# The inverse root of the first norm ahead of the multiplications of h in the last batch, and unread products in two idle stretches of the drain

## What was changed

In steps 57 to 62 `r1_inverse` is called ahead of `h_quantised` on GpSimd; in all other steps the order stays. On TensorE a helper `unused_products` makes n products of 128x256 whose result nobody reads. Eighteen of them stand at the end of the down product of tile 60, ahead of the signal that this product is done, and write the free half of its PSUM bank. Eighteen more stand in the drain between the transposes of h of tile 62 and the down product of that tile, behind a wait for the first part of the last tile's h.

```diff
@@ down(i)
-                    pe.matmul(ps_y[:, 0:D], ht_h[:, FC - 1, :], wd_l[:, FC - 1, :], start=False, stop=True)\
-                        .then_inc(y_done, 1)
+                    mm = pe.matmul(ps_y[:, 0:D], ht_h[:, FC - 1, :], wd_l[:, FC - 1, :], start=False, stop=True)
+                    if i == LAST_TILE - 3:
+                        mm = unused_products(ps_y[:, D:2 * D], 18)
+                    mm.then_inc(y_done, 1)
+
+            def unused_products(dst, n):
+
+                for _ in range(n):
+                    mm = pe.matmul(dst, wd_h[:, 0, 0:P], wd_h[:, 1, :], start=True, stop=True)
+                return mm
@@ the drain on TensorE
             h_transposes(last - 1, 0)
             h_transposes(last - 1, 1)
+            pe.wait_ge(last_h_done, 1)
+            unused_products(ps_g[:, 1, D:2 * D], 18)
             down(last - 1)
@@ the last branch of the step on GpSimd
                     r1_variance(prev)
-                    h_quantised(dn)
-                    r1_inverse(prev)
+                    if s // NT == NB - 1:
+                        r1_inverse(prev)
+                        h_quantised(dn)
+                    else:
+                        h_quantised(dn)
+                        r1_inverse(prev)
                 decay_half(now, 0)
                 decay_half(now, 1)
```

## The program it belongs to

```python
Q = _xpos(X @ W_Q); K = _xpos(X @ W_K, downscale=True); V = X @ W_V
p_attn = jax.nn.softmax(jnp.einsum('bqd,bkd->bqk', Q, K), axis=-1) * D[None, :, :]
x = _layernorm(X + jnp.einsum('bqk,bkv->bqv', p_attn, V))
...
h = silu(fp4_linear(x, w_gate)) * fp4_linear(x, w_up)      # 704 wide
out = _layernorm(x + fp4_linear(h, w_down))
```

## The kernel as it stood

| What | Value |
|---|---|
| time, median of 3 | 1050.21 us (1047.21 to 1051.68) |
| the profiled execution: its own time, its span | 1049.24 us, 1047.1 us |
| busy over the span: PE, DVE, ACT, POOL | 96%, 84%, 55%, 72% |
| share of the chain that ended last: PE, DVE, issue, POOL | 84%, 6%, 4%, 3% |
| one step of the last batch (h multiplications at 947.44, 961.15, 974.85) | 13.70 us |
| TensorE busy and granted clock, 960 to 976 us | 15.91 of 16 us, 1.00 |
| the same, 1016 to 1020 us | 2.60 of 4 us, 1.00 |
| the same, 1020 to 1024 us | 2.43 of 4 us, 0.84 |
| the same, 1024 to 1028 us | 4.00 of 4 us, 0.74 |
| the same, 1032 to 1036 us | 1.25 of 4 us, 1.00 |
| the same, 1036 to 1040 us | 3.48 of 4 us, 0.57 |
| 128x256 products of the down product that starts at 1035.11 | start 0.12 us apart up to 1036.28, 0.21 us apart after it |

### One profiled run, no edit

How to read it: one execution, slowest core, us unless ns; L and a number is a source line. 1 busy time by engine, 2 the same in 40 slices (tenths; PEclk the granted TensorE clock), 3 DMA queues, 4 the chain that set the end, 5 groups by cost and what they waited for, 6 DMA issues and landing times.

```text
span 1047.1 us, 20119 instructions
## 1 busy us (share of the span) xinstructions
PE 1007.6 (96%) x6756; PEld 941.3 (90%) x6756; DVE 883.3 (84%) x1751; ACT 573.5 (55%) x1385; POOL 754.9 (72%) x973
## 2 busy tenths in 40 slices
PE   5799999999999999999999999999999999999986
PEld 4688999999989999999999999999999999999975
DVE  7978888788888888888788888888889888888886
ACT  2554556455556555556555555645555565565543
POOL 5866878677677876869767687867768787766653
PEclk9899999999999999999999999999999999999998
DMA  8020102101111101201011010210111110000000
GB/s 298 1 71 12 61 12 81 36 17 61 34 59 41 61 11 42 81 12 61 22 51 61 22 56 16 81 37 16 61 35 58 41 62 11 22 21 22 21 16 21
DMA packets 28245, 47.23 MB, mean 45 GB/s; under 512 B 2800, under 2 KB 21488, under 8 KB 26224
## 3 DMA queue, kind: packets, MB, share of 16 engines
q1 hardware_dynamic: 27056, 44.64, 13.0%
q10 hardware_dynamic: 1088, 1.31, 0.4%
HBM read 37.55 MB, written 8.39 MB: 44 GB/s over the span
## 4 chain that ended last, share of the span: by engine, by line
PE 84%; DVE 6%; issue 4%; POOL 3%; DMA 2%; ACT 1%; SPq 0%; POOLq 0%; ACTq 0%; DVEq 0%
PE ps_g L465 11%; PE ps_g L466 11%; PE ps_g L467 11%; PE ps_oy L465 8%; PE ps_t L474 8%; PE ps_oy L467 8%; PE ps_oy L466 8%; PE ps_s L465 5%; PE ps_s L467 5%; PE ps_s L466 5%; PE ps_oy L474 1%; DMA out<-yout 1%; POOL h L1731 1%; DMA xin<-x_t 1%; PE ps_oy L606 1%
## 5 line engine op out<-in xcount | busy, mean ns | idle before, releaser
L1731 POOL TENSOR_TENSOR h<-h,hsc 128x704 f32<-128x704 f32 x252 | 200.0, 815 | 139.4 <-DVE h L1331 107.9
L465 PE MATMUL ps_g<-wgu_h,xqt_h 128*128 128x352 f32 x504 | 170.9, 339 | 3.3 <-issue 2.9
L1823 POOL TENSOR_TENSOR prob<-prob,decay_t 128x512 f32<-128x512 f32 x128 | 162.8, 1292 | 1.0 <-ACT prob L915 1.0
L466 PE MATMUL ps_g<-wgu_l,xqt_h 128*128 128x352 f32 x504 | 162.9, 323 | 0.0
L467 PE MATMUL ps_g<-wgu_h,xqt_l 128*128 128x352 f32 x504 | 162.9, 323 | 0.0
L465 PE MATMUL ps_oy<-v_h,pt_h 128*128 128x256 f32 x512 | 149.5, 292 | 1.7 <-DVE first_down L1235 1.1
L467 PE MATMUL ps_oy<-v_h,pt_l 128*128 128x256 f32 x512 | 144.6, 282 | 0.0
L466 PE MATMUL ps_oy<-v_l,pt_h 128*128 128x256 f32 x512 | 144.6, 282 | 0.0
L915 ACT ACTIVATE prob<-ps_s,nmax 128x1024 f32<-128x1024 f32 x64 | 71.3, 1114 | 83.7 <-DVE nmax L1380 83.7
L465 PE MATMUL ps_s<-k_h,q_h 128*128 128x512 f32 x256 | 106.5, 416 | 5.9 <-POOL q_l L1707 5.9
L1291 DVE SCALAR_TENSOR_TENSOR th<-th,ps_g 128x352 f32<-128x352 f32 x125 | 65.1, 521 | 51.7 <-ACT th L864 50.3
(11 more groups left out here) (247 smaller groups left out, 3037.1 us busy)
## 6 DMA issues: line engine op xcount, KB each, us to landing
rope_t<-rope SPq DMA_DIRECT2D x15, 1024.0 KB, 5.1
xres<-x SPq DMA_DIRECT2D x64, 128.0 KB, 2.0
out<-yout SPq DMA_DIRECT2D x63, 128.0 KB, 1.7
xin<-x_t SPq DMA_DIRECT2D x15, 512.0 KB, 3.8
first_rope<-rope SPq DMA_DIRECT2D x2, 512.0 KB, 9.9
decay_t<-decay SPq DMA_DIRECT2D x1, 960.0 KB, 14.4
first_down<-w_down SPq DMA_DIRECT2D x1, 704.0 KB, 12.5
first_gate_up<-w_gate SPq DMA_DIRECT2D x2, 256.0 KB, 6.2
```

The source lines that it names most:

```text
L465: pe.matmul(dst, a_h, b_h, start=(start and i == 0), stop=False)
L466: pe.matmul(dst, a_h, b_l, start=False, stop=False)
L1731: return tt(blocks(dst), blocks(src), sc[:, which, at:at + n].unsqueeze(2).to_broadcast([P, n, QB]), ALU.mult)
L1823: tt(prob[:, keys], prob[:, keys], decay_t[:, lo:lo + CW], ALU.mult).then_inc(decayed, 1)
```

## Forecast, written ahead of the run

The prediction took TensorE, busy 15.91 of 16 us, to bound the kernel in the last batch. Gains of 0.4 + 1.4 + 0.6 = 2.4 us led to 1047.9 us, range 1045.3 to 1050.4.

## On the chip

| | before | after |
|---|---|---|
| time, median of 20 runs | 1048.19 us (1045.44 to 1051.68) | 1045.12 us (1043.97 to 1048.84) |
| the profiled execution: its own time, its span | 1049.24 us, 1047.1 us | 1044.37 us, 1042.3 us |

A forecast was written before the change was run, and what follows sets the result against it.

The forecast's parts named there:

- The new order: GpSimd, last batch: inverse root before h removes TensorE's 0.35 us pause; net 0.05 to 0.1 us a step, 0.4 together.
- The first filling: TensorE's first drain gap: clock kept, ten last gate and up products cost 0.17 instead of 0.32 us; 1.4 us gained.
- The second filling: TensorE's second drain gap: eight products 0.12 instead of 0.21 us apart; GpSimd's h and second norm then limit; 0.6 us left.
- The slower way: Unread products take 3.8 instead of 2.2 us, overrun both gaps by 1.1 us: 1053.6 us; chance of over 0.5% slower 0.03.

## Afterwards

### Why the prediction was right in sum, and what its terms missed

The main cause of the measured gain is that the two fillings (18 unread products in each of two idle stretches of TensorE) together keep TensorE's clock at 1.00 for as long as it has work in the drain. With both fillings and the old order the kernel reached the ratio of the whole change, 0.9976 (0.9966 to 0.9987), and from the h multiplication of tile 60 to the end it took 47.30 us against 48.85 before. Inside the traces that is two thirds of the gain; the other third, 0.76 us, is the new order's. The forecast was 2.4 us less, and the ratio says 2.5 us (1.6 to 3.5). The measured median of 1045.12 us lies 2.8 us below the 1047.9 forecast, and 0.2 us under the range's lower end of 1045.3. Of the 2.8 us, 2.0 come from the starting point: the median before, 1050.21 us of three runs, was 1048.19 over twenty. The ratio on the old median gives 1047.7, inside the range.

- **The new order, forecast at 0.4 us.** The mechanism was right: VectorE's norm no longer waits 1.14 us for the inverse root, TensorE's pause of 0.35 us ahead of the transposes of prob is gone, and the later h costs TensorE about 0.17 us (in one step, the first transpose of h starts 0.21 us behind the product ahead of it and not 0.12, and the next product 0.66 us behind that and not 0.58), where 0.2 was forecast. From landmark to landmark the two traces differ by 0.31 us in step 57, by nothing in the next, and by 0.10 to 0.13 in the four behind it, where 0.05 to 0.1 a step was forecast; why step 57 gains most is not shown. The term was too small: 0.58 to 0.77 us by the four traces with the new order, 0.76 in the profiled execution of after. With the order alone the ratio was 0.9988 (0.9977 to 0.9999). With both fillings there the timed runs show nothing more from it (0.9976 with and without), but 0.76 us is 0.07%, less than intervals of 0.1% to either side can tell.
- **The first filling, forecast at 1.4 us.** It fit its gap as forecast, with 0.55 us left ahead of the next work, and ten products of 384 columns start 0.17 us apart and not 0.32. From tile 60's h to the down product of tile 62 the two traces differ by 1.51 us, close to the forecast. But the term was sized from one execution. In two other executions without this filling the same distance was 0.91 and 0.80 us longer than the filled 35.35, because the half-clock stretch had begun while TensorE was still idle. That the trace of after is set beside the one with the most slow products, so that the forecast came close, is luck.
- **The second filling, forecast at 0.6 us.** This is the step that failed between the two profiled executions. It did raise the clock over tile 62's down product, but between the profiled executions only 0.07 us was left from the start of that product to the end. The prediction named GpSimd and the second norm as the next limits and overlooked the output buffer: ScalarE's mean for that norm writes the buffer that the store of the tile before still reads, and waits 0.57 us for it. With a buffer of its own for that tile the same stretch fell from 11.92 to 11.49 us. This size, too, changes with the execution: without the second filling the stretch took 11.99 us before, 12.51 with the new order alone, 12.54 with the first filling alone and 14.40 with the own buffer, and with it 11.92 to 11.96 (11.49 with the own buffer). Against 12.51 and 12.54 the filling is worth the forecast 0.6 us; against the one execution from which it was sized, in which the low clock began only at the tenth of that down product's 17 products, it is worth almost nothing.
- **The slower way** (the products run at the lower clock and overrun the gaps) did not come: 18 products took 2.32 to 2.40 us in gaps of 2.7, in all traces at 1.00.

The sum agreed with the ratio because two terms missed in opposite directions, which is luck: the traces of before and after give 0.76 + 1.51 + 0.07 = 2.34 us where 0.4 + 1.4 + 0.6 = 2.4 was forecast. What stays open is the sum of the parts in the timed runs: alone, the first filling gave 0.9998 (0.9988 to 1.0008) and the second 1.0006 (0.9993 to 1.0019), yet both together 0.9976. Inside the traces, from the h multiplication of step 57 to the end, they gave 0.97 and 0.73 us alone (0.71 of the 0.73 ahead of the second filling, by where the low clock fell) and 1.51 together, so no such jump is seen there. Two explanations are possible, and neither is shown. An execution in which one gap is still open can lose much at it, as the 14.40 us show. And the part ahead of step 57, which scattered by 3.5 us, may run differently in different kernels: it was short (912.8 to 913.0 us) in all three traces with both fillings, 914.8 and 915.9 us long in those with one filling alone, but short too (912.4) in the one with the new order alone.

### What to carry to other kernels

Work that nobody reads can pay when it fills an idle stretch of TensorE that a low clock follows, provided that it surely ends before the real work is ready. It should be judged with all such gaps filled: here each filling alone showed nothing in the timed runs. Size the cost of a low clock from several executions, since where it falls differs: here one filling was worth 0.03, 0.59 or 2.91 us by the execution it was set beside. Compare distances between landmarks rather than spans: here the spans said 4.8 us, of which 2.46 lay ahead of the change. When a stretch is made faster, look also for the store that still reads the buffer to be rewritten.

### What the hardware showed that was not expected

The granted clock fell behind a TensorE gap of 2.7 us in all seven such gaps that were left open in the eight traces, but at different places: at about 1022.7 us for a gap that had begun at 1018.6 in the trace of before, and at 1017.6 for one that had begun at 1015.2 in that with the new order alone. The Trainium skill, "TensorE: Matmul & The Clock Gate", section "What's actually happening", tells that one kernel shows different numbers of slow products at its start in different runs. The traces show the same in the middle of the work: the last gate and up product had ten, four and three slow products (0.32 us apart and not 0.17) in the three traces with the gap ahead of it open. Behind six of the seven gaps the low clock lasted 3.3 to 3.5 us, but once 10.2, though TensorE was busy for 9.08 us of that.
